# Attention plus ternary FFN on one core: reordering the end of each attention batch and the end of the FFN

### What does this kernel compute?

```python
# attention, on n = layernorm(x)
q = rms_norm(n @ q_w + q_b, nq_s)                    # over all 2048 columns
k_txt = rms_norm(txt_ctx @ k_w + k_b, nkt_s);   v_txt = txt_ctx @ v_w + v_b
k_img = rms_norm(img_ctx @ ki_w + ki_b, nki_s); v_img = img_ctx @ vi_w + vi_b
x = x + (sdpa(q, k_txt, v_txt) + sdpa(q, k_img, v_img)) @ o_w + o_b
# FFN, on n = layernorm(x)
def act_quant(a):     # by row, to whole numbers
    scale = 127.0 / clip(max(abs(a)), EPS); return clip(round(a * scale), -128, 127) / scale
h = silu(act_quant(n) @ ternary(w1).T) * (act_quant(n) @ ternary(w3).T)
x = x + act_quant(h) @ ternary(w2).T
```

### What does the change do?

In the core's last slots, the output tile of the third group's last rows, `("o", 2, 3)`, goes from slots 70 and 71 to slot 74, behind the values of head 15. The statistics of the next x go from slot 66 to 68, its normalisation from 71 to 70, its low halves from 72 to 74 (behind the low half of head 15's values). The first FFN tiles go two slots later in the last batch. The residual's `bn_stats` run beside the last four output parts rather than at the start of the next head (or, for the last batch, in the FFN's fourth tile), and the second part of the LayerNorm factors is made in FFN tile 4 rather than 3.

In the FFN's last tiles TensorE makes the last gate and up products ahead of the down products of tiles 12 and 13. VectorE takes the last tile's row maximum in three parts and rounds 640 of its 1408 columns, ScalarE the other 768. The sums and stores of tiles 12 and 13 stand behind the last tile's rounding.

```diff
-            [50, 51, 54, 55, 58, 59, 62, 63] + list(range(64, 72))
+            [50, 51, 54, 55, 58, 59, 62, 63] + list(range(64, 70)) + [74, 74]
-        FFN_SLOT = 66
+        FFN_SLOT = 68
-        STATS_SLOT, XN_SLOT = 66, 71
+        STATS_SLOT, XN_SLOT, XLOW_SLOT = 68, 70, 74
+        F_ACT = 768
# SyncE, FFN
             def turn_hidden(t):
                 sp.wait_ge(s_hq, t + 1)
+                if t == TILES - 1:
+                    sp.wait_ge(s_hql, 1)
...
-                if inside(t - 2):
+                if inside(t - 2) and t not in (TILES - 2, TILES - 1):
+                    if t == TILES:
+                        store_out(t - 4)
+                        store_out(t - 3)
                     store_out(t - 2)
# ScalarE, FFN: hidden_round and hidden_whole
+                n = F if t < TILES - 1 else F_ACT
# VectorE, attention
+            def residual_part(b, i):
+                dve.wait_ge(s_res, 16 * b + 12 + i + 1)
+                dve.bn_stats(rest[:, i, :], xres[:, i, :]).then_inc(s_lnm, 1)
...
             def head(b):
-                if b:
-                    residual_statistics(b - 1)
...
-                    if b < NB - 1 and s == XN_SLOT + 1:
+                    if b < NB - 1 and s == XLOW_SLOT:
                         x_low(b + 1)
...
                     job_read(b, ("o", NC - 1, i))
+                    residual_part(b, i)
+                residual_statistics(b)
# VectorE, FFN
+            def hidden_part_max(f):
+                t, (c0, n) = TILES - 1, FCH[f]
+                dve.wait_ge(s_h, 3 * t + f + 1)
+                step(dve.tensor_reduce(hpm[:, f:f + 1], f_h[t % 2][:, c0:c0 + n], AX.X, ALU.max,
+                                       apply_absolute_value=True))
...
+            def last_hidden_part():
+                t = TILES - 1
+                rest_ = slice(F_ACT, F)
+                dve.wait_ge(s_hs, t + 1)
+                dve.wait_ge(s_hq, t)
+                step(dve.tensor_scalar(f_h2[:, rest_], f_h[t % 2][:, rest_], fhm[:, 2, t:t + 1], MAGIC, ALU.mult,
+                                       ALU.add))
+                dve.wait_ge(s_ht[t % 2], 16 * (t // 2))
+                dve.tensor_scalar(f_hq[t % 2][:, rest_], f_h2[:, rest_], MAGIC, None, ALU.subtract)\
+                   .then_inc(s_hql, 1)
...
                 if inside(t):
+                    if t == TILES - 1:
+                        hidden_part_max(0)
                     hidden(t, 1)
+                    if t == TILES - 1:
+                        hidden_part_max(1)
                     hidden(t, 2)
                     hidden_scale(t)
-                if t == 3:
-                    residual_statistics(NB - 1)
+                    if t == TILES - 1:
+                        last_hidden_part()
+                if t == 4:
                     layernorm_factors(1)
-                if inside(t - 2):
+                if inside(t - 2) and t != TILES - 2:
+                    if t == TILES - 1:
+                        out_rows(t - 3)
                     out_rows(t - 2)
# TensorE, FFN
                 if inside(t):
                     gate_up(t)
-                if inside(t - 2):
+                if inside(t - 2) and t != TILES - 2:
+                    if t == TILES - 1:
+                        down(t - 3)
                     down(t - 2)
```

More of the change, by code:

```diff
@@ L142, in build @@
         ffac = sb("ffac", [P, 3, TILES], F32)
+        hpm = sb("hpm", [P, 3], F32)
         smax = sb("smax", [P, 8, 2], F32)
@@ L331, in build @@
         s_hq = sem("hidden_quantised")
+        s_hql = sem("last_hidden_part_quantised")
         s_ht = [sem(f"hidden_turned_in_place{r}") for r in range(2)]
@@ L1157, in hidden_round @@
                 wait(act, s_hq, t)
-                act.activation(f_h2, f_h[t % 2], ACT.Identity, scale=fhm[:, 2, t:t + 1], bias=magic[:, 0:1])\
-                   .then_inc(s_hr, 1)
+                n = F if t < TILES - 1 else F_ACT
+                act.activation(f_h2[:, 0:n], f_h[t % 2][:, 0:n], ACT.Identity, scale=fhm[:, 2, t:t + 1],
+                               bias=magic[:, 0:1]).then_inc(s_hr, 1)
             def hidden_whole(t):
@@ L1165, in hidden_whole @@
                     act.wait_ge(s_ht[t % 2], 16 * (t // 2))
-                act.activation(f_hq[t % 2], f_h2, ACT.Identity, bias=unmagic[:, 0:1]).then_inc(s_hq, 1)
+                n = F if t < TILES - 1 else F_ACT
+                act.activation(f_hq[t % 2][:, 0:n], f_h2[:, 0:n], ACT.Identity, bias=unmagic[:, 0:1])\
+                   .then_inc(s_hq, 1)
             act.activation(csc[:, 0:1], tiny[:, :], ACT.Square).then_inc(s_warm, 1)
@@ L1384, in v_constants @@
                 step(dve.tensor_scalar(csv[:, :], uwg[:, :, 1], csc[:, 0:1], None, ALU.mult))
+            def residual_part(b, i):
+                dve.wait_ge(s_res, 16 * b + 12 + i + 1)
+                dve.bn_stats(rest[:, i, :], xres[:, i, :]).then_inc(s_lnm, 1)
             def residual_statistics(b):
-                for i in range(NT):
-                    dve.wait_ge(s_res, 16 * b + 12 + i + 1)
-                    dve.bn_stats(rest[:, i, :], xres[:, i, :]).then_inc(s_lnm, 1)
                 for i in range(NT):
@@ L1682, in hidden @@
                                          op0=ALU.mult, op1=ALU.mult).then_inc(s_h, 1)
+            def hidden_part_max(f):
[3 more added lines that the diff above has]
+                                       apply_absolute_value=True))
             def hidden_scale(t):
                 dve.wait_ge(s_h, 3 * t + 3)
-                step(dve.tensor_reduce(fhm[:, 0, t:t + 1], f_h[t % 2], AX.X, ALU.max, apply_absolute_value=True))
+                if t < TILES - 1:
+                    step(dve.tensor_reduce(fhm[:, 0, t:t + 1], f_h[t % 2], AX.X, ALU.max, apply_absolute_value=True))
+                else:
+                    hidden_part_max(2)
+                    step(dve.tensor_reduce(fhm[:, 0, t:t + 1], hpm[:, :], AX.X, ALU.max))
                 step(dve.tensor_scalar(fhm[:, 1, t:t + 1], fhm[:, 0, t:t + 1], EPS_Q, 1.0 / 127.0, ALU.max, ALU.mult))
```

### What did one profiled run look like?

One profiled execution on the slowest core, in us unless ns is written; L12 is line 12 of the kernel. 1 busy time (PEld: TensorE's weight loads), 2 busy tenths in 40 slices (PEclk: granted clock), 3 DMA queues, 4 the chain that ended last, 5 costly groups with the idle time before them and its releaser, 6 DMA issues.

```text
span 1285.0 us, 21041 instructions
## 1 busy us (share of the span) xinstructions
PE 1183.2 (92%) x6167; PEld 607.5 (47%) x6167; DVE 1076.9 (84%) x3014; ACT 898.6 (70%) x2024; POOL 455.1 (35%) x959
## 2 busy tenths in 40 slices
PE   4976289999899999999899999998999999998997
PEld 2455234444345844444358544443486444444443
DVE  6898578999858889999579699996797999958884
ACT  6999838877338767876297588771875887737674
POOL 0332104555114335554034255550241555522320
PEclk9987689999999999999999999999999999999998
DMA  9859577998595859998968599989776899793443
GB/s 349 308 197 388 201 294 157 188 219 158 111 276 165 287 175 237 185 200 156 254 191 248 192 205 185 221 151 209 248 207 236 195 187 210 134 301 86 105 110 86
DMA packets 404819, 263.80 MB, mean 205 GB/s; under 512 B 348225, under 2 KB 365249, under 8 KB 393442
## 3 DMA queue, kind: packets, MB, share of 16 engines
q1 hardware_dynamic: 404440, 262.39, 77.9%
q10 hardware_dynamic: 266, 0.08, 0.0%
HBM read 138.91 MB, written 36.86 MB: 137 GB/s over the span
## 4 chain that ended last, share of the span: by engine, by line
PE 47%; DVE 12%; issue 8%; ACT 4%; POOL 2%; DMA 1%; DVEq 0%; ACTq 0%
PE psum L1747 13%; PE psum L1748 13%; PE psum L1749 13%; PE psum L1967 5%; DVE ring L1626 4%; ACT ring L1105 3%; PE psum L1977 3%; POOL snmax L872 2%; DVE ring L1610 2%; DVE xres L1578 1%; DVE smax L1610 1%; DMA pt<-ring 1%; DVE qt L1636 0%; DVE kt L1243 0%; DVE fhm L1687 0%
## 5 line engine op out<-in xcount | busy, mean ns | idle before, releaser
L1105 ACT ACTIVATE ring<-ring,snmax 128x257 f32<-128x257 f32 (+1 forms) x512 | 254.7, 499 | 120.4 <-POOL snmax L872 120.4
L1747 PE MATMUL psum<-xc,ws 128*128 128x255 f16 (+2 forms) x768 | 241.0, 314 | 23.1 <-ACT ring L998 10.4
L1748 PE MATMUL psum<-xc,ws 128*128 128x255 f16 (+2 forms) x768 | 240.8, 314 | 0.0
L1749 PE MATMUL psum<-xc,ws 128*128 128x255 f16 (+2 forms) x768 | 240.7, 313 | 0.0
L1610 DVE CUSTOM_DVE_ANT_0 ring<-psum,rob,rq 128x257 f32<-128x257 f32 (+1 forms) x512 | 225.2, 479 | 2.6 <-PE psum L1749 2.6
L1626 DVE SCALAR_TENSOR_TENSOR ring<-ring,srp 128x257 f16<-128x257 f32 (+1 forms) x512 | 223.3, 481 | 0.4 <-ACT ring L1114 0.3
L872 POOL TENSOR_SCALAR snmax<-smax 128x2 f32<-128x2 f32 x256 | 85.5, 334 | 278.1 <-DVE smax L1610 277.9
L882 POOL TENSOR_SCALAR ring<-ring,srec 128x255 f16<-128x255 f32 x256 | 140.9, 550 | 25.4 <-DMA pt<-ring 1.3
L1114 ACT ACTIVATE ring<-ring,srp 128x257 f16<-128x257 f32 x256 | 127.8, 499 | 1.5 <-POOL srp L878 1.5
L1747 PE MATMUL psum<-ws,qt 128*128 128x512 f16 x256 | 98.7, 385 | 11.6 <-DVE qt L1636 11.6
L1747 PEld LDWEIGHTS psum<-xc,ws 128*128 128x128 f16 x768 | 76.8, 100 | 63.4 <-issue 22.2
(11 more groups left out here) (252 smaller groups left out, 2494.4 us busy)
## 6 DMA issues: line engine op xcount, KB each, us to landing
ws<-w_split SPq DMA_DIRECT2D x50, 1024.0 KB, 6.6
ws<-w_split SPq DMA_DIRECT2D x60, 512.0 KB, 5.3
w_split<-ws SPq DMA_DIRECT2D x16, 1024.0 KB, 5.2
w_split<-pt SPq DMA_DIRECT2D x8, 1024.0 KB, 8.6
vt<-in_L_ffn_w_dram SPq DMA_DIRECT2D x8, 704.0 KB, 9.2
ffn_t<-vt SPq DMA_DIRECT2D x3, 1408.0 KB, 10.5
qt<-in_L_xattn_q_w_dram SPq DMA_DIRECT2D x8, 512.0 KB, 9.7
vt<-in_ctx_dram SPq DMA_DIRECT2D x4, 1024.0 KB, 6.1
```

What stands on the lines that cost most here:

```text
L1105: e = act.activation(exps(n)[:, c0:c1], exps(n)[:, c0:c1], ACT.Exp, bias=snmax[:, n % 8, k:k + 1], accum_out=ssum[:, n % 8, k:k + 1])
L1747: pe.matmul(dst, lh, rh, start=first, stop=False)
L1748: pe.matmul(dst, lh, rl, start=False, stop=False)
L1749: return pe.matmul(dst, ll, rh, start=False, stop=last)
```

### What were the times without the change?

| what | before |
|---|---|
| median of 3 runs | 1288.61 us |
| profiled execution, its own time | 1286.78 us |
| span of that execution | 1285.0 us |
| granted TensorE clock, mean | 0.969 |
| TensorE busy | 1183.2 us (92%) |
| VectorE busy | 1076.9 us (84%) |
| ScalarE busy | 898.6 us (70%) |
| GpSimd busy | 455.1 us (35%) |

### Faster or slower?

Run time stayed within half a per cent, down by 0.45%.

| what | before | after |
|---|---|---|
| median of 8 runs each | 1288.53 us | 1283.45 us |
| range | 1287.11 to 1291.16 us | 1281.34 to 1285.48 us |
| ratio after to before, 95% interval | | 0.9955 (0.9945 to 0.9964) |
| profiled execution: own time, span | 1286.78, 1285.0 us | 1284.85, 1283.1 us |
| TensorE busy | 1183.2 us | 1179.1 us |

The change is faster by 5.1 us by the medians, where 12 us were forecast; 1283.45 us lies just inside the forecast range of 1269.5 to 1284 us. (The profiled execution of after is one of its slower runs: the spans differ by 1.9 us only.)

A forecast was written before the change was run, and what follows sets the result against it. The prediction took TensorE to set the end where the change acts, nearly all of the chain of waits being matmuls. Its terms, 8 + 2.5 + 1.5 = 12 us off 1288.6 us, gave 1276.5 us, range 1269.5 to 1284.

The forecast's parts named there:

- the FFN's start: At the FFN's start TensorE waits 3.1 us once for VectorE, behind residual statistics and factors; 2.5 us counted as gained.
- nearly all of the chain of waits is matmuls: Where the change acts, TensorE was said to set the end, with only few stretches in which it stands still.
- I count 8 of the 11.6 us as gained: At the four cores' ends TensorE waits 11.6 us for the low half of head 15's values; 8 us gained.
- go behind: At a core's end, the next x's low halves (2.49 us on VectorE in the third) follow head 15's low half.
- The doubt about the transposes: At the cores' ends, TensorE without its tile waits as long for the transposes; only the FFN's start gains, about 1286.5 us.
- The FFN's end: Around the last two down products TensorE stands still for 2.35 and 2.02 us; about 1.5 of 4.4 us come back.

### Why was the prediction wrong?

The forecast was 12 us of gain: 8 us from the end of the four attention batches, 2.5 us from the FFN's start, 1.5 us from its end. The direction was right; 5.1 us came, by the medians of 1288.53 and 1283.45 us. That the sign and the range held is luck, owed to the FFN's two small terms: alone, the three parts measured a loss of 1.7 us, a gain of 4.3 us and a gain of 2.2 us by their ratios. (Two small slips stand in the forecast's sums: 1288.6 less 12 is 1276.6 us, and less 2.5 us it is 1286.1 us. And "nearly all of the chain of waits is matmuls" was too strong: the page of the kernel before gives TensorE 47% of the span in that chain, VectorE 12%, "issue" 8%.)

**Main cause.** The gain of the batches' ends was given back in the next heads, through a late reduction on GpSimd. The batch-end part of the change alone took 1289.71 us, 1.2 us more than before by the medians. With one extra GpSimd reduction of a constant, which moves GpSimd's reconfiguration (the stretch from its instruction MODIFY_POOL_CONFIG to its first reduction over partitions) to the end of the batch, where GpSimd is idle, the same part took 1281.97 us; the whole change with it took 1275.67 us instead of 1283.45 us. The same extra reduction in the kernel before changed nothing measurable (1287.71 us, ratio 0.9979 to 1.0006). So the reconfiguration cost the changed kernel 7.8 us by the medians, about 6 us by the ratios, that it did not cost the old one.

**The step that failed** is "I count 8 of the 11.6 us as gained", and in it that the next x's low halves "go behind" at no cost. It took a wait that shrinks on TensorE for time that arrives at the end, and looked only as far as the end of the batch. Behind the batch stands a head whose context scale depends on a GpSimd reduction over partitions; ScalarE waits for that scale, and TensorE for ScalarE's squares of the query tiles. The reduction came 5.6 to 8.1 us after MODIFY_POOL_CONFIG before the change and 7.9 to 10.6 us after it, and 14.3 to 16.8 us behind the batch's last output sum before, 16.6 to 19.3 us after. There the slack of the head ends. In the three later heads of the kernel before, of the changed kernel and of its three parts alone, the reduction came up to 16.8 us behind that sum ten times, and TensorE never waited for the squares; five times it came 17.3 us or more behind it, and TensorE always waited. In the changed kernel these waits were 0.5 and 2.2 us in one head and 1.0 and 2.2 us in the next; behind the last the granted clock was 0.62 (932 to 936 us).

**What was right in that term.** The output tile did fill the wait for the low half of the last head's values: it fell from 11.6 to 4.7 us. The doubt about the transposes, named as the strongest way to no gain, was right in part: without its tile TensorE waited for them 2.60 and 4.39 us at the ends of the second and third batch, where it had waited 0.79 and 0.98 us. In the third batch that ate the whole gain (4.19 us of both waits before, 4.39 us after), and over the four ends both waits together fell from 13.4 to 11.0 us only. Even so the batch-end part was worth 6.8 us once the reconfiguration was out of the way. That this is close to 8 us is in part luck, since the forecast had no term for the clock. Two traces with the extra reduction, one execution each, without and with the batch-end part, show both: the two waits at the four ends fell from 13.5 to 10.6 us, and the granted clock over the last 20 us of the four batches went from 0.83, 0.91, 0.83 and 1.00 to 1.00, 1.00, 0.84 and 1.00.

**The FFN's start** was right in its mechanism and too small: the statistics and factors moved alone took 1283.08 us, 4.3 us by the ratio (2.8 to 5.5 us by its interval) and 5.5 us by the medians, against 2.5 us forecast. The forecast took 2.5 of the 3.15 us of wait and nothing else. In the trace of the kernel before, 24 products behind the wait ran in 7.80 us at a granted clock that fell to 0.53, against 4.92 us for 23 of them without the wait; but three of five traces with this wait show no slow products behind it (4.91 us). So the clock behind the wait may be a part of the surplus; how large a part stays open.

**The FFN's end** alone took 1285.82 us, 2.2 us of gain by the ratio (0.7 to 3.7 us by its interval) and 2.7 us by the medians, so the 1.5 us forecast are not contradicted. That the down product of tile 14 would wait for VectorE's sum behind the last rounding was right (2.72 us).

**What stays open** is why the reconfiguration took longer in the heads of the changed kernel. The busy share of the DMA engines between MODIFY_POOL_CONFIG and the reduction was near 1 before (0.92 to 1.02) as after (0.98 to 1.03), so its level doesn't tell the two apart. Its end may: the change moved the next x's low halves to slot 74, SyncE issues the next head's loads behind their transposes, and against the batch's end these started 13.9 to 16.1 us ahead before and 10.8 to 12.5 us ahead after. GpSimd reached MODIFY_POOL_CONFIG 8.7 us behind the batch's end in both, and the reduction came as the burst of transfers ended (busy share 1.02, then 0.16 around it before and 0.18 after, in the fourth batch's head). That the burst holds up the reconfiguration is not shown: no run moved the loads alone.

### What carries over to other kernels?

When work at the end of a stage is put in another order, list what the next stage waits for that TensorE does not release, a transfer, or an engine's reconfiguration, and see how much slack each had in the old trace; the gain ends where that slack does. Look also at what stands in a queue behind the work that "goes behind": here it was the next head's loads. An idle time marked "issue" in front of the first use of a GpSimd reduction is worth a test: place a dummy call of it where GpSimd is idle anyway. A wait of 3 us on TensorE can cost more than its length where the rows behind it show slow products, but read more than one execution before pricing that.

### What did the runs show of the hardware?

Between MODIFY_POOL_CONFIG and the first reduction over partitions GpSimd ran nothing for 5.6 to 10.6 us in the later heads of the kernel before, the changed kernel and its batch-end part alone, while casts on GpSimd around the reductions in a head ran without such an instruction. Started at a batch's end (the whole change with the early reduction) the same stretch still took 5.9 to 7.6 us, but there nothing waited for it. And behind a wait of 3.2 us on TensorE the next products ran in 7.80 us in one trace, 6.5 us in another and 4.91 us in three more: the fall of the granted clock behind such a wait (0.53 in the first, 1.00 in the batch-end part alone) came in some executions and not in others.
